# One gather fewer for the second image of each pair, its 128 rows fetched one by one on SyncE and ScalarE instead

### What is the reference?

```python
D, H, E, K = 128, 8, 128, 8
qh = (q_tok @ Wq.T + bq).reshape(-1, H, 2, 64)
sub_scores = einsum('nhcf,hcef->nhce', qh, keys)      # two halves of 128 keys, per head
# top 8 of each half, their 64 sums, top 8 of those: 8 rows for each of 8 heads = 64 per token
# weights: softmax over the 8 of a head
# out = sum over the 64 rows of  weight * gelu(q_tok . w_down_embed[row]) * w_up_embed[row]
```

### Which lines change?

The second image of each pair gets 61 gathers instead of 62, so 256 of its rows are left over: columns 61 and 62 of all 126 tokens and the four that the spare lanes do not cover. They are fetched one by one: 176 by SyncE (it fetched 128) in 11 batches of 16, and 80 by ScalarE in 10 batches of 8, each batch one load of eight registers and eight DMAs. The first image stays as it was, 62 gathers and 128 single rows on SyncE. Column 61 of the second image goes to a new tile, `second_rows`. SyncE makes the list of row numbers with one more small DMA, and waits with that until ScalarE is done with the list of the pair before. DVE writes three columns of row numbers instead of two. The order of the pieces in the loop is another one for PE, ScalarE and DVE; the order of the start (`START`) is not touched.

```diff
-GC = (62, 62)
+GC = (62, 61)
 GCOLS = max(GC)
-SINGLES = 128
+SINGLES = tuple(KPT * S - c * LANES for c in GC)
 BATCH = 16
+ON_ACT, ACT_BATCH = 80, 8
+ON_SP = (SINGLES[0], SINGLES[1] - ON_ACT)
+ACT_FETCHES = ON_ACT // ACT_BATCH
...
     "act": """
-        b_hnT1 b_logits b_m0 a_ck b_m1 b_m2 b_m3 e_softmax1 b_m4 z_dots7b a_xnT b_m5 z_values7a b_m6 b_m7
-        z_values7b b_m8 a_hnT b_m9 z_back1 b_m10 b_m11 a_cT b_m12 b_m13 e_dots0b e_values0a e_values0b b_m14
-        b_m15 e_dots1b e_values1a a_v b_hnT2 a_expsa b_q a_expsb a_pTa a_pTb b_k e_dots2b e_values1b b_v b_expsa
-        b_expsb b_pTa b_pTb e_values2a e_dots3b b_oT e_values2b e_dots4b e_values3a b_hnT3 b_qha b_qhb
-        e_values3b e_dots5b e_values4a e_values4b e_values5a e_back0 a_oT e_values5b e_dots6b e_values6a
-        e_values6b b_softmax0
+        b_hnT1 e_softmax1 b_logits b_m0 a_ck b_m1 b_m2 b_m3 b_m4 a_xnT b_m5 z_dots7b z_values7a z_values7b b_m6
+        b_m7 a_hnT b_m8 z_back1 e_fetch0 b_m9 b_m10 e_fetch1 b_m11 a_cT b_m12 e_dots0b e_fetch2 e_values0a b_m13
+        b_m14 e_dots1b e_values0b b_m15 e_fetch3 e_fetch4 e_fetch5 e_dots2b a_v b_hnT2 a_expsa b_q a_expsb a_pTa
+        b_k e_values1a a_pTb e_fetch6 e_values1b b_v b_expsa b_expsb b_pTa b_pTb e_dots3b e_fetch7 b_oT
+        e_values2a e_values2b e_values3a b_hnT3 b_qha b_qhb e_dots4b e_values3b e_dots5b a_oT e_values4a
+        e_values4b e_values5a b_softmax0 e_back0 e_dots6b e_fetch8 e_values5b e_values6a e_values6b e_fetch9
     """.split(),
     "dve": """
-        b_norm1 a_x a_cs b_router b_m1 a_enh z_dots7a b_m2 b_m3 e_sm1_1 z_dots7b b_m4 z_values7a b_m5 e_idx1
-        a_h0 b_m6 b_m7 b_m8 a_down b_m9 z_sum1 e_take b_m10 b_m11 e_dots0a e_dots0b b_m12 e_values0a a_q
-        e_dots1a b_m13 e_dots1b a_k b_m14 e_values1a b_m15 b_m16 b_norm2 a_mx1 e_dots2a a_mx2 e_dots2b b_mx1
-        b_mx2 a_pvb e_sm2_1 e_dots3a e_values2a e_dots3b e_dots4a b_pvb e_dots4b e_values3a b_out e_values4a
-        e_dots5a e_dots5b e_values5a b_keys0a b_keys0b e_sum0 b_best0a b_best0b b_keys1a b_idx0 e_dots6a
-        e_dots6b b_keys1b b_best1a e_values6a b_best1b b_sm1_0 a_out b_sm2_0 b_kept1
+        b_norm1 a_x e_sm1_1 a_cs z_dots7a b_router b_m1 a_enh b_m2 b_m3 e_idx1 z_dots7b b_m4 z_values7a a_h0
+        b_m5 b_m6 b_m7 b_m8 a_down z_sum1 e_take e_dots0a b_m9 b_m10 e_dots0b b_m11 e_values0a e_dots1a a_q
+        b_m12 e_dots1b b_m13 e_values1a b_m14 a_k e_dots2a b_m15 b_m16 b_norm2 e_dots2b a_mx1 a_mx2 b_mx1 b_mx2
+        e_dots3a e_values2a e_dots3b e_values3a e_dots4a a_pvb b_pvb b_out e_dots4b e_sm2_1 e_dots5a e_dots5b
+        e_values4a e_values5a b_keys0a b_keys0b b_best0a b_best0b b_sm1_0 e_dots6a b_keys1a e_dots6b e_sum0
+        b_keys1b b_idx0 e_values6a b_best1a b_best1b a_out b_sm2_0 b_kept1
...
-            return moved_rows[:, j, :] if r == QK - 1 else single_rows[:, j, :]
+            return (second_rows, single_rows[:, j, :], moved_rows[:, j, :])[r - QK]
+
+        def place_of(j, i):
+
+            rest = S - 2 * GC[j]
+            if i < S:
+                return single_rows[i:i + 1, j, :]
+            i -= S
+            if i < rest:
+                return moved_rows[2 * GC[j] + i:2 * GC[j] + i + 1, j, :]
+            return second_rows[i - rest:i - rest + 1, :]
...
             def enlist(pair, j):
 
+                if j == 1 and (not isinstance(pair, int) or pair > 0):
+
+                    sp.wait_ge(act_listed.sem, act_listed.at(pair, 0))
+                    sp.sem_inc(passed_sp, 1)
                 sp.wait_ge(singles_sb[j].sem, singles_sb[j].at(pair, 1))
...
+                    if j == 1:
+                        sp.dma_start(singles[0:1, j, S + rest:], singles_idx[:, j, 0:1]).then_inc(listed[j].sem, 16)
...
                 fetches(pair, 1, (0,))
                 move(pair, 2)
-                fetches(pair, 1, (1, 2))
+                fetches(pair, 1, (1, 2, 3))
                 move(pair, 3)
-                fetches(pair, 1, (3, 4))
+                fetches(pair, 1, (4, 5, 6))
                 move(pair, HQ)
-                fetches(pair, 1, (5, 6))
+                fetches(pair, 1, (7, 8, 9))
                 move(pair, HQ + 1)
-                fetches(pair, 1, (7,))
+                fetches(pair, 1, (10,))
...
+            def e_fetch(part):
+                def fetch(pair):
+                    if part == 0:
+                        act.wait_ge(listed[1].sem, listed[1].at(pair, listed[1].per))
+                        act.sem_inc(passed_act, 1)
+                        act.wait_ge(up_mm.sem, up_mm.at(pair - 1, 2 * HQ))
+                        act.sem_inc(passed_act, 1)
+                    at = ON_SP[1] + part * ACT_BATCH
+                    _, rows_of = nc.values_load_multi_w_load_instructions(
+                        singles[0:1, 1, at:at + ACT_BATCH], [mybir.EngineType.Activation], min_val=0,
+                        max_val=(NE * NE - 1) * ROW_BYTES,
+                        skip_runtime_bounds_check_because="the list holds row numbers made of two places below 128, times the bytes of a row")
+                    for i, row in enumerate(rows_of):
+                        act.dma_start(place_of(1, at + i).bitcast(U8), row_bytes[:, bass.ds(row, ROW_BYTES)]
+                                      ).then_inc(fetched_act.sem, 16)
+                    if part == ACT_FETCHES - 1:
+                        act.sem_inc(act_listed.sem, 1)
+                return fetch
...
+                        if gathers_of(k) < QK - 2:
+                            dve.sem_inc(passed_dve, 1)
+                            dve.wait_ge(fetched_act.sem, fetched_act.at(pair, fetched_act.per))
```

More of the change, by code:

```diff
@@ L101 @@
     "pe": """
[L102 to L106, removed]
@@ L107 @@
-        e_up4a b_keys1a e_up4b a_oT b_spread0 a_out e_up5a e_up5b e_up6a b_spread1 e_up6b
+        a_x b_hnT1 a_cs b_logits b_mh0 b_mh1 a_ck b_mv1 a_enh b_mh2 b_mv2 b_mh3 b_mv3 a_xnT b_mh4 b_mv4 b_mh5
+        b_mv5 a_h0 b_mh6 b_mv6 b_mh7 z_up7a a_hnT b_mv7 b_mh8 b_mv8 a_down z_up7b z_back1 b_mh9 b_mv9 b_mh10
+        b_mv10 b_mh11 a_cT b_mv11 b_mh12 b_mv12 b_mh13 a_q b_mv13 b_mh14 a_k b_mv14 b_mh15 b_mv15 e_up0a b_mv16
+        e_up0b a_v a_scoresa a_scoresb b_hnT2 b_q a_pTa b_k a_pTb a_pva b_v b_scoresa b_scoresb a_pvb e_up1a
@@ L108 @@
+        e_up1b b_pTa b_pTb b_pva b_pvb b_oT b_out e_up2a e_up2b b_hnT3 b_qha b_qhb b_keys0a e_up3a a_oT b_keys1a
+        e_up3b a_out e_back0 b_spread0 e_up4a e_up4b e_up5a e_up5b e_up6a e_up6b b_spread1
     """.split(),
     "act": """
-        b_hnT1 b_logits b_m0 a_ck b_m1 b_m2 b_m3 e_softmax1 b_m4 z_dots7b a_xnT b_m5 z_values7a b_m6 b_m7
-        z_values7b b_m8 a_hnT b_m9 z_back1 b_m10 b_m11 a_cT b_m12 b_m13 e_dots0b e_values0a e_values0b b_m14
-        b_m15 e_dots1b e_values1a a_v b_hnT2 a_expsa b_q a_expsb a_pTa a_pTb b_k e_dots2b e_values1b b_v b_expsa
@@ L296, in fusion_program @@
         single_rows = sb("single_rows", [S, 2, 2 * D])
-        singles_idx = sb("singles_idx", [S, 2, 2], U32)
-        singles = sb("singles", [1, 2, SINGLES], U32)
+        singles_idx = sb("singles_idx", [S, 2, 3], U32)
+        second_rows = sb("second_rows", [S, 2 * D])
+        singles = sb("singles", [1, 2, max(SINGLES)], U32)
         last_list = sb("last_list", [1, 2, QK], U32)
@@ L331, in fusion_program @@
         mask_sb = signal("mask_sb", 0)
-        passed_pool, passed_pe, passed_dve, passed_sp = (
-            ctx.enter_context(nc.semaphore("passed_" + e)) for e in ("pool", "pe", "dve", "sp"))
+        passed_pool, passed_pe, passed_dve, passed_sp, passed_act = (
+            ctx.enter_context(nc.semaphore("passed_" + e)) for e in ("pool", "pe", "dve", "sp", "act"))
         patches_in = signal("patches_in", 16)
@@ L399, in fusion_program @@
         singles_sb = [signal(f"singles_sb{j}", 1) for j in range(2)]
-        listed = [signal(f"listed{j}", 32) for j in range(2)]
-        fetched = [[signal(f"fetched{j}{h}", 16 * SINGLES // 2) for h in range(2)] for j in range(2)]
+        listed = [signal(f"listed{j}", (32, 48)[j]) for j in range(2)]
+        fetched = [[signal(f"fetched{j}{h}", 16 * ON_SP[j] // 2) for h in range(2)] for j in range(2)]
+        fetched_act, act_listed = signal("fetched_act", 16 * ON_ACT), signal("act_listed", 1)
         moved = [signal(f"moved{n}", 2 * 2 * 16, credit=2 * 2 * 16) for n in range(SLOTS)]
@@ L484, in enlist, with fetch @@
             def enlist(pair, j):
+                if j == 1 and (not isinstance(pair, int) or pair > 0):
+                    sp.wait_ge(act_listed.sem, act_listed.at(pair, 0))
+                    sp.sem_inc(passed_sp, 1)
                 sp.wait_ge(singles_sb[j].sem, singles_sb[j].at(pair, 1))
                 sp.sem_inc(passed_sp, 1)
+                rest = S - 2 * GC[j]
                 with nc.allow_non_contiguous_dma(reason="one index of a token to one place of the list"):
-                    sp.dma_start(singles[0:1, j, 0:S], singles_idx[:, j, 0:1]).then_inc(listed[j].sem, 16)
```

(32 more changed lines are left out.)

### Where does the old version spend its time?

How to read it: one execution, slowest core, us unless ns; L and a number is a source line. 1 busy time by engine, 2 the same in 40 slices (tenths; PEclk the granted TensorE clock), 3 DMA queues, 4 the chain that set the end, 5 groups by cost and what they waited for, 6 DMA issues and landing times.

```text
span 2677.2 us, 54069 instructions
## 1 busy us (share of the span) xinstructions
PE 1716.8 (64%) x10784; PEld 1433.2 (54%) x10784; DVE 1854.1 (69%) x10669; ACT 1122.6 (42%) x3503; POOL 1891.9 (71%) x1988
## 2 busy tenths in 40 slices
PE   6948586684847668484766848576674857665312
PEld 4737465574736547464654647465564746554212
DVE  2567886768777676877867687776768778674722
ACT  1304445262533526253352625436252533534313
POOL 0037777777777777777777777777777777777776
PEclk8859697777969777796977868687886868776655
DMA  3013333333333333333333333333333333333333
GB/s 127 1 46 114 110 115 109 116 109 115 109 109 115 108 115 110 114 111 109 115 109 114 110 115 109 110 114 109 114 109 115 110 109 111 108 109 111 108 110 97
DMA packets 126577, 286.38 MB, mean 107 GB/s; under 512 B 45448, under 2 KB 60008, under 8 KB 126056
## 3 DMA queue, kind: packets, MB, share of 16 engines
q0 software_dynamic: 95232, 260.17, 32.9%
q1 hardware_dynamic: 30936, 23.46, 2.9%
q10 hardware_dynamic: 144, 0.39, 0.0%
HBM read 277.74 MB, written 2.06 MB: 105 GB/s over the span
## 4 chain that ended last, share of the span: by engine, by line
POOL 47%; issue 21%; DVE 19%; PE 9%; ACT 2%; DMA 1%; DVEq 1%; POOLq 0%; ACTq 0%; SPq 0%
POOL s_ring L445 47%; PE ps L606 7%; DVE s_ring L1466 3%; DVE s_h L1288 2%; DVE s_i L1329 2%; DVE s_s L1318 2%; DMA s_ring<-rows,s_idx 1%; DVE s_bpos L1348 1%; PE ps L895 1%; ACT s_ring L1079 1%; DVE s_best L1343 1%; PE ps L742 1%; ACT s_prob L998 1%; DVE s_stats L1146 1%; PE ps L611 0%
## 5 line engine op out<-in xcount | busy, mean ns | idle before, releaser
L445 POOL DMA_INDIRECT s_ring<-rows,s_idx x1984 | 1891.7, 953 | 775.6 <-issue 602.6
L1079 ACT ACTIVATE s_ring<-s_ring,s_val 126x128 f32<-126x128 f32 x1970 | 597.2, 400 | 180.6 <-DVE s_val L1489 179.6
L1466 DVE CUSTOM_DVE_ANT_0 s_ring<-s_ring,ps 126x128 f32<-126x128 f32 x1970 | 427.9, 281 | 318.7 <-DMA s_ring<-rows,s_idx 266.4
L895 PE MATMUL ps<-s_w_tok,s_ring 126*128 126x126 f32 x1970 | 340.9, 334 | 351.1 <-ACT s_ring L1079 334.7
L895 PEld LDWEIGHTS ps<-s_w_tok,s_ring 126*128 126x128 f32 x1970 | 292.1, 178 | 378.8 <-ACT s_ring L1079 343.1
L606 PE MATMUL ps<-s_w_moe,s_hidT 128*126 128x128 f32 x2048 | 296.6, 292 | 71.2 <-DVEq L1294 53.4
L606 PEld LDWEIGHTS ps<-s_w_moe,s_hidT 128*126 128x126 f32 x2048 | 277.6, 203 | 110.2 <-ACT s_hidT L1033 63.6
L1288 DVE SCALAR_TENSOR_TENSOR s_h<-ps,s_wmoe,s_h 126x128 f32<-126x128 f32 x1024 | 287.5, 343 | 66.5 <-PE ps L606 39.8
L606 PE MATMUL ps<-s_hnTB,s_w_moe 128*128 128x252 f32 x1024 | 295.6, 416 | 0.0
L1033 ACT ACTIVATE s_hidT<-ps 128x504 f32<-128x504 f32 x256 | 148.1, 584 | 272.1 <-PE ps L606 272.1
L606 PEld LDWEIGHTS ps<-s_hnTB,s_w_moe 128*128 128x128 f32 x1024 | 191.9, 208 | 26.0 <-issue 10.4
(11 more groups left out here) (172 smaller groups left out, 2505.8 us busy)
## 6 DMA issues: line engine op xcount, KB each, us to landing
s_single_rows<-rows SPq DMA_DIRECT2D x4032, 1.0 KB
s_ring<-rows,s_idx POOLq DMA_INDIRECT x1984
s_patches<-patches SPq DMA_DIRECT2D x16, 294.0 KB
s_w_moe<-pack_moe SPq DMA_DIRECT2D x1, 4128.0 KB, 16.0
s_moved_rows<-s_ring SPq DMA_DIRECT2D x192, 16.0 KB
out<-s_y SPq DMA_DIRECT2D x32, 63.0 KB
s_moved_rows<-rows SPq DMA_DIRECT2D x92, 1.0 KB
s_h<-txt SPq DMA_DIRECT2D x16, 77.0 KB
```

Source lines behind the costliest of these rows:

```text
L445: pool.indirect_dma_start(ring[:, k % SLOTS, r, :], None, rows, bass.IndirectOffsetOnAxis(ap=idx[:, k // HQ, col:col + 1], axis=0),).then_ ...
L895: last = pe.matmul(ps[0:D, 7, j * S:(j + 1) * S], row_of(k, r)[:, D:2 * D], ident[0:S, 0:S], start=k % HQ == 0 and r == 0, stop=k % HQ == ...
L1079: last = act.activation(row, row, ACT.Copy, scale=val[:, k % 2, r:r + 1])
L1466: dve.tensor_tensor_reduce(out=row, in0=row, in1=qcur[:, k // HQ, :], scale=1.0, scalar=0.0, op0=ALU.mult, op1=ALU.add, accum_out=xd[:, b, ...
```

### What were the times without the change?

| | before |
|---|---|
| time, median of 3 (lowest to highest) | 2676.36 us (2675.38 to 2676.81) |
| the profiled execution, its own time | 2679.06 us |
| its span | 2677.2 us |
| PE busy | 1716.8 us, 64% |
| DVE busy | 1854.1 us, 69% |
| ACT (ScalarE) busy | 1122.6 us, 42% |
| POOL (GpSimd) busy | 1891.9 us, 71% |
| chain that ended last, by engine | POOL 47%, issue 21%, DVE 19%, PE 9%, ACT 2% |
| L445, the gathers | x1984, 1891.7 us, mean 953 ns |
| single rows fetched by SyncE | 4032 to single_rows, 92 to moved_rows |
| mean DMA rate | 107 GB/s |

### What was expected?

The prediction took GpSimd to bound the kernel where the change acts. Its sum was 2676.4 - 20.1 (gathers removed) + 2 (slip) = 2658 us, range 2653 to 2692 us.

### Did it help?

The kernel now needs 1.7% more time.

The changed kernel takes 2722.45 us (median, 2720.48 to 2722.93) against 2676.59 us: 1.0172 times the time before, 95% interval 1.0157 to 1.0187. It is 46 us slower.

The account below looks back on a forecast made before the run.

Parts of the forecast that it names:

- one gather a pair is worth 16 x 1.26 = 20.1 us: On GpSimd, one gather of 1.26 us leaves each of 16 pairs, all on the path setting the end: 20.1 us off.
- ScalarE has room for 42 us more: On ScalarE, 80 rows and 10 loads add some 42 us a pair: 70 + 42 = 112 us of 155, fitting by sum.
- SyncE slips by 6 to 11 us and catches up after the last batch: On SyncE, three batches between two moves take about 20 us; moves slip 6 to 11 us, then catch up.
- ScalarE's fetches only take time, with 2 us for all slip: On ScalarE, in-order fetches of 4 us stand between links for DVE and PE; the order hides most, 2 us slip allowed.
- The way to the other side, 157.5 us a pair and 2705 us: ScalarE's 42 us stretch the DVE, ScalarE and PE loop to 157.5 us a pair; about 2705 us; chance of slower 0.25.
- the sign it named: On GpSimd, if that loop stretches to 157.5 us a pair, GpSimd waits 3 us in each pair.
- PE's release came only just in time before: Before the change, PE's release of a buffer already comes only just in time, read from six waits of 0.3 us.

### Why was the prediction wrong?

The prediction was 2658 us, faster; the kernel takes 2722.45 us. The main cause is where SyncE writes the list of the second image: after six batches and the move of quarter 1. The change left the list at that place, but ScalarE now needs it for its first batch of fetches, which stands ahead of an expert activation. So ScalarE stood waiting for it (6.1 us in one pair, 7.8 in the next), and SyncE, ScalarE, PE, GpSimd and DVE closed into a loop of 159.5 us a pair where GpSimd alone needs 155.5. GpSimd waited 63.7 us for PE to give buffers back, where it had waited 1.8. With the list written after the second batch, and nothing else touched, the same kernel took 2667.26 us, 55 us less, and GpSimd waited 7.8 us.

- **That one gather a pair is worth 16 x 1.26 = 20.1 us.** Right, if kernels of the same order are compared: the new order with 62 gathers took 2687.34 us, the new order with 61 and the list early 2667.26 us, 20.1 us apart (each time is good to some 3 us); in their traces the gathers and the gaps between them take 19.5 us less. Against the kernel before only 9 us are left, since the order by itself costs 11 us (1.0041, 1.0027 to 1.0055). The prediction had set 2 us for all such slips: the term of its sum that failed.
- **That ScalarE has room for 42 us more.** Right, and the work is somewhat less than that. A batch of eight took some 3.5 us with its load, 35 us a pair. With row numbers from a constant list, so without the wait, all 80 fetches were in and the kernel took 2666.6 us; without fetches and wait 2669.5 us. So issue time alone costs nothing here that can be measured. One reason is in the timeline below: ScalarE issues while activations that it has already handed on still run.
- **That SyncE slips by 6 to 11 us and catches up after the last batch.** This step failed. It looked at the stretch between two moves of gathered rows, never at the whole pair. SyncE's time outside its waits is 128 us a pair before and 149 after; it had waited 376.0 us in all for gathers to arrive and after waits 8.6. It doesn't catch up, and writes the list late, also because the new order gives it the sum that it stores later (153.7 us of waiting for it instead of 68.3).
- **That ScalarE's fetches only take time, with 2 us for all slip.** The step that cost the forecast. A fetch also waits, for its list, and the prediction never asked when that list is written: in the trace of before, below, SyncE writes it at 1307.56, some 55 us after the first list, behind all that SyncE does in between. A wait and a duration in the same loop can't be priced apart: the wait alone took the kernel from 2669.5 to 2680.5 us, the fetches alone from 2669.5 to 2666.6, both together to 2722.5.
- **The way to the other side, 157.5 us a pair and 2705 us.** Near in size (159.5 us, 2722 us), and the sign it named was the right one: GpSimd waits for PE's release, 63.7 us instead of 1.8. But it gave the cause to ScalarE's issue time alone, and that falls: with all 80 fetches, but no wait for the list, the kernel took 2666.6 us. The issue time costs only together with the wait. Its premise, that PE's release came only just in time before, is not shown by six waits of 0.3 us either: the gaps between gathers are 0.305 us anyway.

SyncE's two lists of a pair in the kernel before, the first image's and then the second's (start us, us taken):

```profile
1252.32 0.88 SPq L489 DMA_DIRECT2D s_singles<-s_singles_idx  x1
1307.56 0.85 SPq L489 DMA_DIRECT2D s_singles<-s_singles_idx  x1
```

SyncE's load as such is not the cause either: with the list early SyncE still does all of it and waits for no gather but 0.8 us, and the kernel is at GpSimd's pace. When SyncE's store was moved instead, which takes its wait for DVE's sum away, the kernel took 2694.87 us: then the list waited for the gathers of quarter 1. So two loops seem to go through the late list (the second is read from one trace, no run cut it by itself); of the cuts that were run, only the two at the list itself (written early, or not waited for) brought the whole back. Nor is it TensorE's clock: the granted clock is 0.769 in the trace of before and 0.750 in that of the changed kernel, but 0.753 in the trace with the list early, whose own time was 2670.81 us.

The changed kernel's timeline of ScalarE at the last batch of a pair:

```profile
1283.34 4.79 ACT L1099 ACTIVATE s_ring<-s_ring,s_val 126x128 f32<-126x128 f32 x16 [3.60 <-issue]
1287.80 0.46 ACTq L1116 DMA_DIRECT2D s_second_rows<-rows  x1
1288.03 0.68 ACT L1099 ACTIVATE s_ring<-s_ring,s_val 126x128 f32<-126x128 f32 x2
1288.35 0.22 ACTq L1116 DMA_DIRECT2D s_second_rows<-rows  x1
...
1290.08 0.39 ACT L1099 ACTIVATE s_ring<-s_ring,s_val 126x128 f32<-126x128 f32 x1
1290.22 0.22 ACTq L1116 DMA_DIRECT2D s_second_rows<-rows  x1
```

Eight fetches go out from 1287.80 to 1290.44, and eight activations run in the same time: a batch that follows a row of activations is nearly free, one that follows a wait is not. The Trainium skill, in Advanced Engine Details and Errata, Engine Queue Depths, gives ScalarE a queue of 8 instructions; the eight activations of this place agree with it.

The Trainium skill also says, in DMA: Bandwidth & Descriptors, Issuing engines are not separate DMA queues, that issuing from several engines saves only the issuing sequencer's time. The traces agree as far as they go: a fetch comes every 0.32 us on ScalarE as on SyncE, and the median gather stayed at 946 ns. No run here had all the fetches on one engine.

What is left open: why the new order costs 11 us by the medians. The two traced executions lie only 4.5 us apart (gathers +6.3 us, waits for PE +4.8, issue -4.3, first indices -2.3), so the traces account for less than half of it, and no run took the order apart. Of the 11 us that the wait alone costs, the traces show 8.9 as more waiting for PE, 5.7 of them before 400 us; why the start of the loop pays most of it was not tried.

### What carries over to other kernels?

When work goes to an engine that has room, price what it waits for as well as how long it takes: find who writes its input, and where that stands in the writer's own order. Sum the whole round of a queue engine such as SyncE, whose issue time is in no busy share; when its waits for others fall from 376 to 9 us, it has stopped being ahead, and what it hands on can come late. Before giving up such a change, move the hand-over earlier: here one moved line was worth 55 us.

### What did the runs show of the hardware?

- A fetch of 1 KB whose source is in a register costs its issuer 0.32 us on ScalarE as on SyncE (eight in 2.71 us, sixteen in 5.15), and a list written by SyncE is there 2.0 to 3.4 us after its last DMA starts to be issued (2.7 at 1335.59 in the changed kernel, 3.35 at 1326.62 with the store moved).
- The median gather is 946 or 947 ns in every kernel, but the mean is 953 ns before and 958 after; single gathers of 1.2 to 1.45 us make the difference (31 before, 57 after). With the new order alone the mean is already 1898.0 / 1984 = 957 ns, so ScalarE's fetches are not needed for it. Its cause was not tried.
